# Pairwise field interactions with a top MLP: four passes of two tiles, and the MLP's tail ordered by layers

## The edit

The last pass of four tiles becomes two of two tiles, so there are four passes alike, and `xt` holds two stacks in turn; the staged places go from 24 to 16 and the product slots from 15 to 16. The second half takes the second block in rows form from stage 8 instead of 9. Run length of the ones-matmuls, gather slack, quotas and backlogs of the summing engines and the condition for a second halving get other numbers. The indices are loaded in two parts, and in the first pass the weight loads of stages above 3 wait for the gathers of three stages earlier. The last three rows units are summed by VectorE, and the last stage's rows units come earlier in it. In the tail, tasks go layer by layer for both column halves, and the first layer's early part is added by VectorE (`add`, into `h1t`, then Relu by ScalarE) in place of an identity matmul on TensorE.

```diff
 HALVES = 2
-PASSES = ((0, 2), (2, 4), (4, 8))
+PASSES = ((0, 2), (2, 4), (4, 6), (6, 8))
 PAIRED = 1
...
 SUM_BANKS = 1
-PRODUCT_SLOTS = 15
+PRODUCT_SLOTS = 16
 SCALAR_PAIRS = 4
...
 W_LOADS = 8
-STAGED_TILES = 24
+STAGED_TILES = 16
 X_STACKS = 16
...
 GROUP = 32
-BLOCKS_FROM = ((4, 14), (4, 9))
+BLOCKS_FROM = ((4, 14), (4, 8))
 FEW = 2
-RUN = 10
+RUN = 6
...
 X_AHEAD = 5
+LOADS_AHEAD = 3
+LAST_BY_VECTOR = 3
+LAST_ROWS_BY = 0.8
 LAG = 10
 MLP_PACE = 0.6
-GATHER_SLACK = 12000
+GATHER_SLACK = 9000
 PACE = 1.4
...
-QUOTA = ({"scalar": 0.86, "gpsimd": 0.06, "vector": 0.08},
+QUOTA = ({"scalar": 0.86, "gpsimd": 0.00, "vector": 0.14},
          {"scalar": 0.72, "gpsimd": 0.28, "vector": 0.00},
-         {"scalar": 0.68, "gpsimd": 0.32, "vector": 0.00})
-BACKLOG = {"scalar": 22937, "gpsimd": 14152, "vector": 12078}
-HALVE_TWICE = 1.0
+         {"scalar": 0.50, "gpsimd": 0.40, "vector": 0.10},
+         {"scalar": 0.58, "gpsimd": 0.42, "vector": 0.00})
+BACKLOG = {"scalar": 22937, "gpsimd": 16981, "vector": 9662}
+HALVE_TWICE = 0.4
...
         self.stage_of = [s for s, span in enumerate(self.of_stage) for _ in span]
+        rows = [u for u, unit in enumerate(self.units) if unit.kind == "rows"]
+        self.last_rows = rows[len(rows) - LAST_BY_VECTOR:]
         self.loaded = [s for s, (_, k) in enumerate(self.stages) if width_of(k, D)]
...
                 self.late_tasks = len(self.tasks)
-                for c in range(0, width, w):
-                    self.tasks += [Task("zt", p, layout.row_tiles - 1, c, c + w)]
-                    self.tasks += [Task("h1", p, n, c, c + w, late, True) for n in range(N1)]
-                    self.tasks += [Task("h2", p, n, c, c + w) for n in range(N2)]
-                    self.tasks += [Task("y", p, 0, c, c + w)]
+                parts = range(0, width, w)
+                self.tasks += [Task("zt", p, layout.row_tiles - 1, c, c + w) for c in parts]
+                self.tasks += [Task("h1", p, n, c, c + w, late, True) for c in parts for n in range(N1)]
+                self.tasks += [Task("h2", p, n, c, c + w) for c in parts for n in range(N2)]
+                self.tasks += [Task("y", p, 0, c, c + w) for c in parts]
         self.last_zt = max(t for t, task in enumerate(self.tasks) if task.kind == "zt" and task.p == 0)
...
         wide = self.tiles_of(p) * P
-        before = 0 if p == len(PASSES) - 1 else PASSES[p][0] * P * X_STACKS
+        before = p % 2 * wide * X_STACKS
         return before + k % X_STACKS * wide, wide
+
+    def load_paced(self, n):
+
+
+        p, k = self.stages[self.loaded[n]]
+        return k - LOADS_AHEAD if p == 0 and k > LOADS_AHEAD else None
...
                                blocks=[layout.block_of[k, k, g] for g in range(2)]))
-        at = [((j + 0.5) / len(rows), 0, unit) for j, unit in enumerate(rows)]
+        by = LAST_ROWS_BY if (p, k) == self.stages[-1] else 1.0
+        at = [((j + 0.5) / len(rows) * by, 0, unit) for j, unit in enumerate(rows)]
         at += [((j + 0.5) / len(others), 1, unit) for j, unit in enumerate(others)]
...
         kind, n = turn
-        return {"unit": ("product", n), "transpose": ("x_copy", n), "mlp": ("mlp_out", n)}[kind]
+        if kind == "mlp":
+            return "add" if self.tasks[n].added else "mlp_out", n
+        return {"unit": ("product", n), "transpose": ("x_copy", n)}[kind]
...
         ends = []
-        if p == len(PASSES) - 1:
-            at, _ = self.stack(p, k0)
-            last, wide = self.stack(p, k1 - 1)
-            for q in range(p):
-                lo = PASSES[q][0] * P * X_STACKS
-                if lo < last + wide and at < lo + self.tiles_of(q) * P * X_STACKS:
-                    ends.append((q + 1) * (self.F // 2) - 1)
+        if p >= 2:
+            ends.append((p - 1) * (self.F // 2) - 1)
         if k0 >= X_STACKS:
...
             if n < len(self.loaded) and (self.load_after[n] is None or units_done(self.loaded[self.load_after[n]])) and (
-                    n < W_LOADS or units_done(self.loaded[n - W_LOADS])):
+                    n < W_LOADS or units_done(self.loaded[n - W_LOADS])) and (
+                    self.load_paced(n) is None or have(("gather", 0, 2 * self.load_paced(n) + 1))):
                 return ("load", n), *dma(475, max(400, 2.2 * width_of(stages[self.loaded[n]][1], self.D)))
...
             for t in outs:
-                if have(("mlp", t)):
+                if have(("add" if tasks[t].added else "mlp", t)):
                     return ("mlp_out", t), 0.9 * (tasks[t].c1 - tasks[t].c0) + 160, None
...
         def vector():
+            for t in outs:
+                if tasks[t].added and have(("mlp", t)) and ("add", t) not in done:
+                    return ("add", t), (tasks[t].c1 - tasks[t].c0) / 0.96 + 150, None
             u = todo["product"]
...
             for t in outs:
-                if have(("mlp", t)) and busy["scalar"] > now + 600:
+                if have(("mlp", t)) and not tasks[t].added and busy["scalar"] > now + 600:
                     return ("mlp_out", t), (tasks[t].c1 - tasks[t].c0) / 0.96 + 150, None
...
                     before.append(("next" if task.p else "w1", 0))
-                n = {"zt": 0.85, "h2": 6.8, "y": 3.4}.get(task.kind) or 1.69 * (len(task.tiles) + task.added)
+                n = {"zt": 0.85, "h2": 6.8, "y": 3.4}.get(task.kind) or 1.69 * len(task.tiles)
                 n *= task.c1 - task.c0
...
             credit[best] -= unit.pairs
+            if u in self.last_rows:
+                best = "vector"
             if best == "gpsimd" and queued[best] < HALVE_TWICE * BACKLOG[best]:
...
         mlp_acc = sem("mlp_acc")
+        h1_added = sem("h1_added")
         mlp_out_by = {"scalar": sem("mlp_out_by_scalar"), "vector": sem("mlp_out_by_vector")}
...
         finish_count = count([step for step in order["vector"] if step[0] == "finish"])
+        add_count = count([step for step in order["vector"] if step[0] == "add"])
         sum_count, out_count = {}, {}
...
         def _(sp):
-            sp.dma_start(idx[:, :, :], ids.rearrange("(t p) f -> p t f", p=P)).then_inc(idx_loaded, 16)
+            early = PASSES[0][1]
+            by_tile = ids.rearrange("(t p) f -> p t f", p=P)
+            sp.dma_start(idx[:, 0:early, :], by_tile[:, 0:early, :]).then_inc(idx_loaded, 16)
             sp.dma_start(ident[:, :], eye).then_inc(ident_loaded, 16)
             sp.dma_start(pick[:, :], ones).then_inc(ident_loaded, 16)
+            sp.dma_start(idx[:, early:TILES, :], by_tile[:, early:TILES, :]).then_inc(idx_rest_loaded, 16)
             for kind, n, *_ in order["sync"]:
...
                         wait_units(sp, plan.loaded[max(over)])
+                    if plan.load_paced(n) is not None:
+                        sp.wait_ge(gathered[0][plan.load_paced(n)], 32 * plan.tiles_of(0))
                     at = plan.load_at[n]
...
                     s = n * (F // 2) + f // 2
+                    if f == 0 and n == 1 and t == PASSES[1][0]:
+                        pool.wait_ge(idx_rest_loaded, 16)
                     if f % 2 == 0 and t == PASSES[n][0]:
...
                                    ACT.Copy).then_inc(z_moved, 1)
+                elif kind == "mlp_out" and tasks[n].added:
+                    task = tasks[n]
+                    act.wait_ge(h1_added, add_count[n])
+                    h1 = h1t[:, task.n, task.c0:task.c1]
+                    act.activation(h1, h1, ACT.Relu, bias=b1_sb[:, task.n:task.n + 1]).then_inc(
+                        mlp_out_by["scalar"], 1)
                 elif kind == "mlp_out":
...
                     dve.tensor_reduce(z_of(unit), v, AX.X, ALU.add).then_inc(z_by_vector, 1)
+                elif kind == "add":
+                    task = tasks[n]
+                    dve.wait_ge(mlp_acc, n + 1)
+                    for k, part in enumerate(tasks):
+                        if part.kind == "h1_part" and part.n == task.n:
+                            wait_task(dve, k)
+                    h1 = h1t[:, task.n, task.c0:task.c1]
+                    dve.tensor_tensor(h1, acc("mlp", n)[:, 0, 0:task.c1 - task.c0], h1, ALU.add).then_inc(h1_added, 1)
                 elif kind == "mlp_out":
...
                         pe.wait_ge(x_copied, n + 1)
+                    elif tasks[n].added:
+                        pe.wait_ge(h1_added, add_count[n])
                     else:
...
                     elif task.kind in ("h1", "h1_part"):
-                        if task.added:
-                            wait_operand(task.p, "h1_part", task.c0, n)
-                            pe.matmul(dst, ident[:, :], h1t[:, task.n, cols], start=True, stop=False)
                         wait_operand(task.p, "zt", task.c0, n)
...
                             last = pe.matmul(dst, w1_sb[0:rows, k, task.n * P:(task.n + 1) * P], zt[0:rows, k, cols],
-                                             start=(j == 0 and not task.added), stop=(j == len(task.tiles) - 1))
```

(1 more changed line is left out.)

## What the kernel has to compute

```python
e = stack([tbl_f[ids[:, f]] for f in range(40)], axis=1)   # (1024, 40, 64), f32
i, j = triu_indices(40, k=1)                               # 780 pairs
z = einsum('bpe,bpe->bp', einsum('bpd,pde->bpe', e[:, i], W), e[:, j])
h = concatenate([z, dense_ctx], axis=1)                    # (1024, 796)
h = maximum(h @ W_top1 + b_top1, 0)                        # 512 wide
h = maximum(h @ W_top2 + b_top2, 0)                        # 256 wide
y = h @ W_top3                                             # (1024, 1)
```

## Where the time went without the edit

| | |
|---|---|
| median of 3 runs | 629.03 us (628.97 to 629.03) |
| the profiled execution | 629.39 us, span 627.4 us |
| mean granted TensorE clock | 0.997 |
| TensorE (PE) busy | 598.1 us, 95% |
| ScalarE (ACT) busy | 571.2 us, 91% |
| VectorE (DVE) busy | 487.8 us, 78% |
| GpSimd (POOL) busy | 413.6 us, 66% |
| moved by DMA | 55.23 MB, mean 88 GB/s |
| chain that ended last | PE 92%, ACT 3% |

### One profiled run, no edit

How to read it: one execution, slowest core, us unless ns; L and a number is a source line. 1 busy time by engine, 2 the same in 40 slices (tenths; PEclk the granted TensorE clock), 3 DMA queues, 4 the chain that set the end, 5 groups by cost and what they waited for, 6 DMA issues and landing times.

```text
span 627.4 us, 13969 instructions
## 1 busy us (share of the span) xinstructions
PE 598.1 (95%) x3780; PEld 292.8 (47%) x3780; DVE 487.8 (78%) x481; ACT 571.2 (91%) x4515; POOL 413.6 (66%) x434
## 2 busy tenths in 40 slices
PE   0889999999999999999999999999999999999987
PEld 0435555555556555555355344443443333333344
DVE  0348998999799999998773889888999999997100
ACT  1069999999999999999999999999999999999972
POOL 5777777777788778887787889888888712120000
PEclk9989999999999999999999999999999999999999
DMA  6122444447533444332422112125221222000000
GB/s 201 27 70 70 125 145 127 135 112 261 184 103 81 135 145 150 110 114 53 158 58 69 21 21 76 55 73 194 84 87 25 85 77 73 13 2 1 1 1 0
DMA packets 22702, 55.23 MB, mean 88 GB/s; under 512 B 7745, under 2 KB 9153, under 8 KB 20706
## 3 DMA queue, kind: packets, MB, share of 16 engines
q1 hardware_dynamic: 12386, 43.86, 20.8%
q0 software_dynamic: 10240, 10.51, 8.4%
HBM read 54.33 MB, written 0.00 MB: 87 GB/s over the span
## 4 chain that ended last, share of the span: by engine, by line
PE 92%; ACT 3%; POOL 1%; DMA 1%; issue 1%; DVE 1%; DVEq 0%
PE uacc L979 28%; PE uacc L989 27%; PE zacc L1002 18%; PE side L1030 6%; PE side L961 4%; PE uacc L983 3%; ACT prod L831 3%; PE uacc L1030 2%; PE side L1035 1%; PE uacc L1035 1%; POOL emb L800 1%; DMA emb<-in_tbl,idx 1%; DVE prod L894 1%; PE uacc L1023 1%; DMA idx<-in_ids 0%
## 5 line engine op out<-in xcount | busy, mean ns | idle before, releaser
L831 ACT ACTIVATE prod<-prod 128x64 f32<-128x64 f32 x2208 | 528.0, 251 | 2.6 <-DVE prod L894 2.6
L831 ACT ACTIVATION_READ_ACCUMULATOR prod<-prod 128x1 f32 x2208 | 436.4, 198 | 0.0
L894 DVE TENSOR_TENSOR prod<-uacc,xt 128x1024 f32<-128x1024 f32 (+1 forms) x224 | 247.9, 1121 | 52.7 <-PE uacc L989 47.5
L894 DVE TENSOR_TENSOR prod<-uacc,emb 128x1024 f32<-128x1024 f32 x196 | 236.3, 1216 | 31.5 <-PE uacc L979 30.5
L800 POOL DMA_INDIRECT staged<-in_tbl,idx x192 | 181.7, 946 | 53.1 <-issue 48.8
L979 PE MATMUL uacc<-w_sb,xt 64*128 64x512 f32 x784 | 204.3, 608 | 3.2 <-ACT xt L822 3.0
L989 PE MATMUL uacc<-xt,w_sb 64*128 64x256 f32 (+1 forms) x1144 | 196.8, 457 | 2.1 <-ACT xt L822 2.1
L800 POOL DMA_INDIRECT emb<-in_tbl,idx x128 | 121.1, 946 | 40.6 <-issue 36.0
L811 POOL TENSOR_TENSOR prod<-prod 128x512 f32<-128x512 f32 x110 | 110.7, 1008 | 56.2 <-DVE prod L894 51.0
L989 PEld LDWEIGHTS uacc<-xt,w_sb 64*128 64x128 f32 x1144 | 106.0, 189 | 81.9 <-issue 50.4
L1002 PE MATMUL zacc<-prod,pick 128*32 128x256 f32 (+1 forms) x1264 | 117.1, 452 | 1.3 <-DVE prod L894 1.3
(11 more groups left out here) (34 smaller groups left out, 106.1 us busy)
## 6 DMA issues: line engine op xcount, KB each, us to landing
w_sb<-in_weights SPq DMA_DIRECT2D x6, 1152.0 KB, 5.2
w_sb<-in_weights SPq DMA_DIRECT2D x6, 1024.0 KB, 4.9
w_sb<-in_weights SPq DMA_DIRECT2D x6, 896.0 KB, 6.8
w_sb<-in_weights SPq DMA_DIRECT2D x6, 768.0 KB, 4.5
w_sb<-in_weights SPq DMA_DIRECT2D x6, 640.0 KB, 5.2
w_sb<-in_weights SPq DMA_DIRECT2D x3, 1280.0 KB, 5.9
w_sb<-in_w SPq DMA_DIRECT2D x2, 1792.0 KB, 10.2
w_sb<-in_weights SPq DMA_DIRECT2D x6, 512.0 KB, 7.9
```

Of the source, the lines that this page charges most:

```text
L831: last = act.activation(pv[:, j * D:(j + 1) * D], pv[:, j * D:(j + 1) * D], ACT.Copy, accum_out=zv[:, j:j + 1])
L894: dve.tensor_tensor(v, u_in, e, ALU.mult).then_inc(prod_ready, 1)
```

## Timing with the edit

Change in run time: -1.1%.

The changed kernel takes 622.13 us (median of 4 runs, 622.02 to 622.25) against 629.03 us for the kernel before (628.97 to 629.23) on the same chip: a ratio of 0.989, 95% interval 0.9873 to 0.9907, which is 6.9 us faster. Its profiled execution has a span of 620.3 us, where the one before had 627.4.

The account below looks back on a forecast made before the run. The prediction took TensorE to set the pace in the steady stretches, with the gain at the ends: 629.0 - 2 - 3 - 7.5 = 616.5 us, 8 times in 10 between 609 and 624; faster 0.92.

Parts of the forecast that it names:

- 2 us off the stages: Stage 8: the new block threshold moves four field pairs, over four tiles, to row form, saving ones-matmuls, an estimated 2 us.
- 3 us at the start: Start: the first transpose waits for a gather until 13.66 us; a smaller index load and paced weights bring about 3 us.
- 7.5 us in the tail: Tail: identity matmuls gone, layers interleaved over both column halves, and last sums moved to VectorE, 7.5 us in all.
- the identity matmuls: Tail: eight identity matmul pairs of 0.52 us each leave TensorE, 4.2 us; VectorE's additions hide behind matmuls.
- the order: Tail: each layer's hand-over idles TensorE 0.66 us; by layers, the other half fills most of these, about 2.5 us.
- the last sums: Tail: ScalarE's last sums move to an idle VectorE, so grouped transposes shouldn't wait for them, 1 us more.
- slots, quotas and two narrow passes counted as zero: Stages: splitting the last pass neither starves nor relieves TensorE; slots, run length and quotas count zero, plus or minus 3 us.
- TensorE alone sets the pace: Steady stretches: TensorE sets the pace, busy for 199.22 and 199.82 of 200 us, both granted clocks 1.00.
- The strongest way to a slower kernel: Added pass and tail: small first stages, more shape changes, transposes awaiting both halves' ScalarE sums; 15 us lost, 632 us; slower 0.05.

## Looking back

### Why the prediction was right about direction and place, and almost twice too large

The forecast was 616.5 us, from 609 to 624, faster: 2 us off the stages, 3 us at the start, 7.5 us in the tail. Measured were 622.13 us from 629.03, which is 6.9 us of the 12.5 and inside the range.

**The main cause is the tail, as forecast.** With only the old tail put back (one half of the columns behind the other, identity matmuls on TensorE), the changed kernel took 629.24 us, what it took before; the tail's order and VectorE's additions are worth 7.1 us. The forecast had 4.2 us for the identity matmuls and 2.5 us for the order, 6.7 together (with 1 us for the last sums its terms add up to 7.7, not 7.5). That 6.7 and 7.1 lie so close is luck, for both parts were sized wrongly. The identity matmuls put back alone cost 625.0 - 622.1 = 2.9 us, and without the order by layers taking them away brings just 1.3 us, since TensorE then waits 1.15 us for addition and Relu where it waited 0.66 for the Relu. The price of 0.52 us for a pair was read where the last tile had 64 rows; with 80 rows it is 0.43 us. The order undone alone costs 627.9 - 622.1 = 5.8 us. The step that failed here is the addition of two separate prices: the order pays for hiding what the additions lay bare.

**What the last sums on VectorE are worth was not measured by itself.** The forecast gave 1 us for it. Before, ScalarE's last sum was at 607.9 us, ten us after the tail's first transposes, so transposes of both halves at once would have had to wait for it; now its last sum is at 583.9 us, 17 us ahead of them. That part of the change, with the lower quotas, is thus a condition of the order by layers. It was in place in all runs of this study. With three passes as before it, and the changed start, last sums and tail, the traces bound it: TensorE is 1.1 us ahead of the kernel before at the last gathered transposes (513.23 against 514.28 us) and 2.5 us at the tail's first (595.38 against 597.86 us). The difference, an estimated 1.4 us, holds the last sums and the earlier rows units together.

**The tail gained 3 us more than the order and the additions, by a route that the forecast missed.** The earlier threshold was counted as 2 us of ones-matmuls in the stages. In the tail it makes the last tile of transposed z 80 rows high instead of 64. With the old order and identity matmuls put back, the tail with 80 rows took 26.4 us where that of the kernel before took 29.5. With three passes and 64 rows the 32 records of the tail's first layer took 10.08 us, with three passes and 80 rows 7.17 us, as in the changed kernel. With 64 rows the weight loads pause for 0.33 us at each change between 128 rows and 64; with 80 rows the loads follow one another at 0.03 us. Not all of the pause is lost: the layer has 15 such changes and is 2.9 us longer, 0.19 us for each. The Trainium skill says in "TensorEngine Tiling (Array Packing)", Key Properties, that a change of tiling mode drains TensorE, and lists under Available Configurations 64 rows as a mode of its own; by that, the pauses belong to the height, and the trace agrees with 0.33 us at each change between 128 and 64 rows, against 0.03 us between 128 and 80. What the threshold did in the stages was not separated, so no run shows the forecast's 2 us. Its reading was also off: the edit moves a block of eight fields, 16 field pairs of stage 8 and not four, which is why the last tile grows by 16 rows.

**The start was mis-sized: 3 us forecast, 0.9 us measured.** The reasoning was that the first gather's data came late behind indices and weight loads. They did, and the first transpose now starts at 9.34 instead of 13.66 us. But the first products also need the fields of stage 1, the eighth gather, and GpSimd issues a gather each 1.25 us in both kernels, with the DMA engines busy for 0.54 of the first 20 us before and for 0.31 after. Its first gather starts at 3.02 instead of 3.96 us, and these 0.9 us are all that reached the products, at 15.65 instead of 16.52 us. The forecast took the wait at the first transpose for the wait that ends last. Whether these 0.9 us reach the end is not shown either. In the kernel with a part of ScalarE's last sums left out, TensorE was 2.2 us ahead of the changed kernel at the same transposes near 293 us, and only 0.4 us near 346 us; between 257 and 347 us the chain of work that ended last, in the changed kernel, runs through GpSimd, with its gathers of later fields (51%) and halvings (27%), where in the kernel before it runs through TensorE.

**The step that cost most: slots, quotas and two narrow passes counted as zero.** With the three passes, slots, threshold and quotas of before, and the changed tail, last sums and start, the kernel took 620.2 us, 1.9 us less by medians than with four passes, although the tail is 3 us longer there: its tail began at 595.4 us instead of 601.0. No wait of TensorE names the weights `w_sb`, though moved bytes rose from 55.2 to 68.4 MB. What held TensorE up in the last pass was ScalarE. It was busy for 57.2 of 80 us between 380 and 460 us, and for 99.1 of 100 between 460 and 560, with TensorE busy for 96.1. With every fourth of its sums in 24 units of the last pass left out, the order of all engines the same, the kernel took 617.8 us, 4.3 us less, and from the same transposes near 492 us to the tail TensorE needed 104.7 us instead of 108.9. ScalarE held product slots, VectorE waited for a slot (2.5 us between 460 and 560 us, and not at all with fewer sums), and TensorE for VectorE. Why ScalarE's sums bunch there is read from the program and not shown by a run: each pass begins with stages that have no rows units and so no sums for it, two narrow passes have two such valleys, and less is asked of it in the third pass (quota 0.50) than in the last (0.58). Which of the two does more was not tried. The forecast read from the steady stretches that TensorE alone sets the pace; ScalarE's 198.3 of 200 us between 100 and 300 us, in the kernel before, said that any bunching of its work would show.

**The strongest way to a slower kernel** (small first stages, more changes of shape, transposes waiting for both halves' sums, 15 us in all) did not come true as put: the transposes of both halves start without a wait for ScalarE's sums. A loss in the last pass did, of which 4.3 us came back with fewer sums, and it had another reason.

In sum, from the traces: the first products start 0.9 us sooner; the way from there to the tail's transposes takes 4.0 us longer, which is the remainder and was not measured by itself; the tail is 7.1 us shorter by order and additions and about 3 by the height of its last tile. That is -7.0, against 6.9 us gained.

### What to carry to other kernels

A chain of dependent small layers at the end of a kernel is best interleaved over independent halves layer by layer, and work moved off the busiest engine pays more with such an order (2.9 us here) than without (1.3 us), where much of it comes back as a wait. When two engines are both above 98% in a steady stretch, look at how evenly the work of the second one is supplied: at its busy time in stretches of a pass, not over the kernel. A wait that is shortened at the start counts only if it is the last one that the first products need; follow the issuing engine's cadence to the gather that they wait for.

### What the runs showed of the hardware

- Where 64-row and 128-row weights alternate, the weight loads paused for 0.33 us at each change, against 0.03 us between 128 and 80 rows. A pair of first-layer matmuls (128 rows and the last tile, 256 columns) took 10.08/8 = 1.26 us with 64 rows and 7.17/8 = 0.90 us with 80, so the tile with more rows was the cheaper one.
- In one trace, a TensorE that had waited 2.64 us for a gather came back at a granted clock of 0.58, then 0.74, over ten us: a short wait cost more than its length. In the profile of the kernel with three passes and 64 rows the clock between 20 and 50 us was 0.83, where the kernels before and after had 0.94, and its runs spread by 1.6 us where those of the changed kernel spread by 0.2; whether the one causes the other was not tried.
- TensorE's idle time understates a shortage. With ScalarE relieved, the same matmuls from the transposes near 492 us to the tail took 4.25 us less, of which 2.4 us were idle time and 1.9 us busy time (105.4 against 103.5 us): a part of the time was lost inside the trains of matmuls, and not as idle time between them. The Trainium skill says in "Perfetto Trace Analysis", Identifying the Most-Contended Engine, that the busy share of matmuls is not a good measure of how near TensorE is to its limit; here the count of records in a fixed stretch, 452 against 484 in 60 us, was 7% apart where the busy share (0.96 against 0.99) was 3% apart.
